# Splitting a mixture's second weights beside the second and third batch, and parking the halves in DRAM

**Profile.** One profiled execution on the slowest core, in us unless ns is written; L12 is line 12 of the kernel. 1 busy time (PEld: TensorE's weight loads), 2 busy tenths in 40 slices (PEclk: granted clock), 3 DMA queues, 4 the chain that ended last, 5 costly groups with the idle time before them and its releaser, 6 DMA issues.

```text
span 1127.2 us, 20531 instructions
## 1 busy us (share of the span) xinstructions
PE 959.3 (85%) x6831; PEld 580.4 (51%) x6831; DVE 745.4 (66%) x1945; ACT 482.6 (43%) x1058; POOL 279.1 (25%) x246
## 2 busy tenths in 40 slices
PE   6979799886987699999998776888989898876885
PEld 3646465654654477788884432233333333334664
DVE  5392759689688566666654476787676857554666
ACT  4354636343523444444441312446664667531322
POOL 1333716241303044434320001100010011112553
PEclk9999899998988899999999986769997987797998
DMA  9442020005236411111116674513082035242331
GB/s 300 145 131 113 1 76 1 19 13 156 57 126 190 133 49 49 44 54 49 49 39 189 112 170 67 94 31 67 20 120 50 3 101 144 94 150 76 89 98 32
DMA packets 70241, 98.66 MB, mean 88 GB/s; under 512 B 8796, under 2 KB 57183, under 8 KB 67712
## 3 DMA queue, kind: packets, MB, share of 16 engines
q1 hardware_dynamic: 60000, 61.67, 20.6%
q0 software_dynamic: 10144, 35.69, 11.7%
HBM read 71.04 MB, written 27.15 MB: 87 GB/s over the span
## 4 chain that ended last, share of the span: by engine, by line
PE 53%; DVE 29%; ACT 5%; DMA 4%; issue 4%; another core or an unknown queue 2%; POOL 1%; SPq 0%; DVEq 0%; POOLq 0%; ACTq 0%
PE pb L1026 10%; PE pb L1043 7%; DVE MX L1996 5%; PE pb L1133 4%; PE pb L1044 3%; PE pb L859 3%; PE pb L790 3%; PE pb L784 3%; PE pb L826 3%; PE pb L813 2%; PE pb L1157 2%; PE pb L1111 2%; PE pb L869 2%; ACT EX L1446 2%
## 5 line engine op out<-in xcount | busy, mean ns | idle before, releaser
L1389 ACT ACTIVATE m<-pb,b1m 128x128 f32<-128x128 f32 x404 | 115.0, 368 | 180.3 <-PE pb L1026 161.2
L1996 DVE TENSOR_REDUCE MX<-pb 128x1 f32<-128x512 f32 x256 | 158.5, 683 | 44.5 <-PE pb L1111 44.2
L1446 ACT ACTIVATE EX<-pb 128x512 f32<-128x512 f32 x256 | 137.1, 599 | 116.6 <-PE pb L1157 115.8
L1043 PE MATMUL pb<-w,mh 128*128 x404 | 151.0, 383 | 24.9 <-DVE ml L1901 24.6
L1026 PE MATMUL pb<-xt,w1h 128*128 128x128 f16 x1616 | 158.3, 222 | 1.9 <-issue 1.6
L1026 PEld LDWEIGHTS pb<-xt,w1h 128*128 x1616 | 121.8, 100 | 39.6 <-issue 4.2
L784 PE MATMUL pb<-identh 128*128 128x512 f16 x484 | 123.9, 412 | 14.0 <-DVE identh L1555 6.2
L1026 PE MATMUL pb<-xt,w1l 128*128 128x128 f16 x808 | 113.3, 222 | 0.3 <-issue 0.3
L1044 PE MATMUL pb<-w,ml 128*128 x404 | 110.9, 274 | 0.0
L1111 PE MATMUL pb<-KS,QS 48*128 48x512 f32 x256 | 70.5, 536 | 22.6 <-DVE MX L1996 12.1
L784 PEld LDWEIGHTS pb<-identh 128*128 128x128 f16 x484 | 49.0, 104 | 78.5 <-issue 22.1
(11 more groups left out here) (322 smaller groups left out, 1616.7 us busy)
## 6 DMA issues: line engine op xcount, KB each, us to landing
SR<-in_w1m SPq DMA_DIRECT2D x20, 512.0 KB, 5.2
SR<-in_w2m SPq DMA_DIRECT2D x14, 512.0 KB, 3.9
KS<-kd SPq DMA_DIRECT2D x48, 128.0 KB, 5.8
SRW<-in_w2m SPq DMA_DIRECT2D x10, 512.0 KB, 5.4
QS<-qd POOLq DMA_DIRECT2D x18, 256.0 KB, 10.0
kd<-KHL POOLq DMA_DIRECT2D x8, 512.0 KB, 6.4
vd<-VAB POOLq DMA_DIRECT2D x4, 1024.0 KB, 4.3
rows<-HL POOLq DMA_DIRECT2D x8, 512.0 KB, 4.0
```

The lines of the kernel that those rows point to most:

```text
L1043: pe.matmul(k.ap, h, M.w2[hc][:, bass.ds(regs[j] * 4, 2 * D)], start=hc == 0, stop=False)
L1389: ins = act.activation(M.m32[x % 2][:, h4, :], k.ap[:, h4 * TOK:(h4 + 1) * TOK], M.func, bias=M.b1[:, bass.ds(reg + 4 * g + h4, 1)], scale ...
L1446: act.activation(EX[m % len(EX)][:, i, :], k.ap, ACT.Exp, scale=0.25).then_inc(k.out, 1)
L1996: v.tensor_reduce(mx[:, t, 2 * s + j:2 * s + j + 1], k.ap, AX.X, ALU.max).then_inc(k.out, 1)
```

**Timings so far.**

| what | value |
|---|---|
| time, median of 3 runs | 1129.06 us (1114.64 to 1129.7) |
| profiled execution, its own time | 1129.38 us |
| its span in the profile | 1127.2 us |
| mean granted TensorE clock | 0.913 |
| busy: TensorE, VectorE, ScalarE, GpSimd | 959.3, 745.4, 482.6, 279.1 us |
| chain that ended last: TensorE, VectorE, ScalarE, DMA | 53%, 29%, 5%, 4% of the span |

**Task.**

```python
x = x + _L0_xattn_ref(_layernorm(x), ctx, ctx, ...)        # attention, then the dense layer W1, W2
# _L0_ffn_ref, on t = h.reshape(B * S, -1), h = x @ W_in + b_in
logits = t @ W_gate + b_gate
topv, topi = jax.lax.top_k(softmax(logits), 2)
route = jnp.zeros_like(probs).at[rows, topi].set(topv / sum(topv))
mid = relu(jnp.einsum('nd,edh->neh', t, W1) + b1)          # W1: 8 x 256 x 1024
eout = jnp.einsum('neh,ehd->ned', mid, W2) + b2            # W2: 8 x 1024 x 256
x = x + jnp.einsum('ne,ned->nd', route, eout) @ W_out + b_out
x = x + _L1_xattn_ref(...)
x = x + _L1_ffn_ref(...)                                    # second mixture, top 1
```

**Change tried.** The chunks of "p" are loaded and split in the second and third round of the loop (b = 1 and 2), with two source buffers `SR` and two buffers `PH` for the halves. Each chunk's halves are stored to DRAM (`w2_parked`). The loads of "m" start in the fourth round, once the parking is done. When the last dense layer is done, SyncE loads the eight blocks of 1 MB into place (`w2_loads`); the first `down` waits for the loads rather than for the split, and 24 filler products ahead of it go.

```diff
+        PH = [nc.alloc_sbuf_tensor_at(f"PH{i}", [128, 4, 2, D], F16, offset=o) for i, o in enumerate((SR_off + 8 * K, SZ.start + 12 * K))]
+        w2_parked = nc.dram_tensor("w2_parked", (8, 128, 2 * E * D), F16, kind="Internal").ap()
...
-                      p=(blocks(E0.w2h, E0.w2l, a["w2m0"]), SRW + SR, [4, 5, 3, 0, 1, 2, 4, 5, 3, 0, 1, 2, 0, 1, 2, 0]),
+                      p=([(src, PH[i % 2][:, :, 0, :], PH[i % 2][:, :, 1, :]) for i, (src, _, _) in enumerate(blocks(E0.w2h, E0.w2l, a["w2m0"]))],
+                         SR[0:2], turn(16, 2)),
...
-            sp1 = p["split"]("m")
+            sp1, parks = p["split"]("m"), p["split"]("p")
...
-                if b == 2:
+                if b == 1:
+                    next(parks)
+                if b == 3:
                     next(sp1)
...
-                      chain(pause(LATE[b]), islice(sp1, 16)) if b == 3 else None)
+                      (islice(parks, 20), parks, chain(pause(LATE[b]), islice(sp1, 16)))[b - 1] if b else None)
...
-            sp1 = chain(sp1, p["split"]("p"))
...
+            weave(sp1)
+            p["w2_loads"]()
             p["route"](R0)
             ex = p["experts"](E0)
             next(ex)
-            weave(sp1)
             weave(ex)
...  SyncE, split
+                if tag == "p":
+                    w.wait_ge(*lo_token("a"))
                 if tag == "m":
-                    w.wait_ge(sem("x1"), 1)
+                    w.wait_ge(*lo_token("p"))
+                    for i in range(2):
+                        w.wait_ge(sem(f"d_park{i}"), 16 * 8)
...
+                    if tag == "p":
+                        w.wait_ge(*lo_token("p", i))
+                        half = slice(i % 2 * 4 * 2 * D, (i % 2 + 1) * 4 * 2 * D)
+                        load(f"park{i % 2}", w2_parked[i // 2][:, half].rearrange("p (e x n) -> p e x n", x=2, n=D), PH[i % 2][:, :, :, :])
+                    yield
+
+            def w2_loads():
+                w.wait_ge(sem("x1"), NB)
+                for hc in (2, 3, 4, 5, 0, 1, 6, 7):
+                    if hc == 0:
+                        w.wait_ge(*lo_token("m"))
+                    if hc == 7:
+                        w.wait_ge(sem("d01"), 1)
+                    load("dn" + str(hc // 7), E0.w2[hc][:, :], w2_parked[hc])
...  TensorE, down
                     if j == 0:
-                        fill(eD, (24, 0)[L])
-                        w.wait_ge(*lo_token("po"[L]))
+                        if L:
+                            w.wait_ge(*lo_token("o"))
...
+                        if L == 0:
+                            w.wait_ge(sem(f"d_dn{hc // 7}"), 16 * (1 if hc == 7 else 7))
...  ScalarE, split
-                    if tag == "p" and i == 3:
-                        w.wait_ge(sem("x1"), NB)
+                    if tag == "p" and i >= 2:
+                        w.wait_ge(sem(f"d_park{i % 2}"), 16 * (i // 2))
...  VectorE, split and place
-                    if tag == "p":
-                        w.wait_ge(*c.last)
...
+                if r is R0 and b == 0:
+                    w.wait_ge(sem("d_park1"), 16 * 8)
```

More of the change, by code:

```diff
@@ L227, in build @@
         SR0 = [gz(f"SR0_{i}", 128, CH) for i in range(3)]
+        SR_off = FZ.at
         SR = [FZ(f"SR{i}", 128, CH) for i in range(3)]
@@ L239, in build @@
         b2m0 = nc.alloc_sbuf_tensor_at("b2m0", [128, E * D], F32, offset=WA.start)
-        SRW = [nc.alloc_sbuf_tensor_at(f"SRW{i}", [128, CH], F32, offset=WA.start + 4 * i * K) for i in range(3)]
+        PH = [nc.alloc_sbuf_tensor_at(f"PH{i}", [128, 4, 2, D], F16, offset=o) for i, o in enumerate((SR_off + 8 * K, SZ.start + 12 * K))]
+        w2_parked = nc.dram_tensor("w2_parked", (8, 128, 2 * E * D), F16, kind="Internal").ap()
         class Experts:
@@ L415, in build @@
                       m=(blocks(E0.w1h, E0.w1l, a["w1m0"]), SR + SRS, turn(8, 3) + [3, 4, 5, 0, 1, 2, 5, 0]),
-                      p=(blocks(E0.w2h, E0.w2l, a["w2m0"]), SRW + SR, [4, 5, 3, 0, 1, 2, 4, 5, 3, 0, 1, 2, 0, 1, 2, 0]),
+                      p=([(src, PH[i % 2][:, :, 0, :], PH[i % 2][:, :, 1, :]) for i, (src, _, _) in enumerate(blocks(E0.w2h, E0.w2l, a["w2m0"]))],
+                         SR[0:2], turn(16, 2)),
                       n=(blocks(E1.w1h, E1.w1l, a["w1m1"]), SR1, [2, 3, 4, 5, 0, 1, 2, 3]), o=(back_first(blocks(E1.w2h, E1.w2l, a["w2m1"])), SR2, [0, 1, 0, 1, 2, 3, 0, 1]))
         chunk_dma, chunk_at, slot_of, loaded_chunks, split_chunks = {}, {}, {}, {}, 0
-        for tag in "ampno":
+        for tag in "apmno":
             chunks, _, turns = splits[tag]
@@ L605, in fetch @@
                         w.wait_ge(sem("x1"), NB - 1)
-                    if tag == "p" and i < 3:
-                        w.wait_ge(*lo_token("m", (12, 13, 15)[i]))
-                    if tag == "p" and i == 3:
-                        w.wait_ge(sem("x1"), NB)
                     if tag == "n" and i == 4:
@@ L618, in fetch @@
                     load(slot_of[tag, i], shaped(buf, src), src)
-                ahead = 3 if tag in "mp" else 2 if tag == "o" else len(ring)
+                ahead = 3 if tag == "m" else 2 if tag == "o" else len(ring)
+                if tag == "p":
+                    w.wait_ge(*lo_token("a"))
                 if tag == "m":
-                    w.wait_ge(sem("x1"), 1)
+                    w.wait_ge(*lo_token("p"))
+                    for i in range(2):
+                        w.wait_ge(sem(f"d_park{i}"), 16 * 8)
                 if tag == "o":
@@ L636, in experts @@
                 if M.L == 0:
-                    w.wait_ge(*lo_token("p"))
+                    w.wait_ge(sem("x1"), NB)
                     load("b2", b2m0[:, :], a["L0_ffn_b2"].rearrange("e d -> (e d)").partition_broadcast(128))
@@ L768, in sync_program @@
                        load_v=load_v, maxima=maxima, attend_loads=attend_loads, attend=attend, wg_norm=lambda: M.skip(1), gate=gate,
-                       attend_done=attend_done, finish=finish))
+                       attend_done=attend_done, w2_loads=w2_loads, finish=finish))
         def tensor_program(pe):
@@ L1232, in tensor_program @@
                        load_v=lambda b: pause(1), maxima=maxima, attend_loads=nop, attend=attend, wg_norm=wg_norm, gate=gate,
-                       attend_done=nop, finish=nop))
+                       attend_done=nop, w2_loads=nop, finish=nop))
         def scalar_program(act):
@@ L1324, in split @@
                 yield
-                if tag == "p":
-                    w.wait_ge(*lo_token("m"))
                 for i, (_, hi, _) in enumerate(chunks):
-                    if tag == "p" and i == 3:
-                        w.wait_ge(sem("x1"), NB)
+                    if tag == "p" and i >= 2:
+                        w.wait_ge(sem(f"d_park{i % 2}"), 16 * (i // 2))
                     if tag == "m" and i == 8:
@@ L1332, in split @@
                         w.wait_ge(sem("h_lo"), NB)
-                    if tag == "p" and i == 12:
-                        w.wait_ge(*lo_token("p", 8))
                     w.wait_ge(*chunk_dma[tag, i])
```

**Outcome.** Slower: a run takes 1.4% more time than it did.

| what | before | after |
|---|---|---|
| time, median of 10 runs | 1129.21 us | 1142.89 us |
| ratio to before, 95% interval | | 1.0142 [1.0109, 1.0176] |
| profiled execution, its own time | 1129.38 us | 1147.67 us |
| its span in the profile | 1127.2 us | 1145.9 us |
| mean granted TensorE clock | 0.913 | 0.903 |

What follows compares the result with a forecast made beforehand. Bound by TensorE in the expert stage, its start hanging on the second weights' split. Gain 19 us (some 16 for the wait, 2.5 and 1 at the routing) less 9 us charged to the batches: 10 us less, 1119 us, between 1106 and 1133.

Steps and rivals of the forecast that it cites:

- What bounds the expert stage's start: Expert stage: TensorE sets the pace, but the first down product waits for the second weights' split; some 16 us go away.
- The routing's share of the gain: Routing: split products in VectorE's order between its steps; removing them gains 2.5 us before its last products, 1 us earlier.
- The loads in time: Hand-over to the experts: 8.4 MB of parked halves load in 28 us, back by 366 us with a few us to spare.
- I charge 9 us, about half of VectorE's share: Batches two and three: added products, stores and waits lengthen them by 9 us, of VectorE's 20 us of products.
- The strongest way to the other side: Batches: ScalarE and VectorE stall on parked-half stores, 2 us each over 16 chunks; 1162 us; slower by over 2% 0.05.

**Why the prediction was wrong.**

The prediction was 1119 us, 10 us faster, between 1106 and 1133. Measured were 1142.89 us against 1129.21, slower by 1.4%. The main cause of the outcome is that splitting the weights beside the second and third batch costs far more than the wait that it takes away. In the profiled executions the last dense layer ends 28.6 us later (351.04 against 322.45 us), and the start of the experts gives back only 14. With fourteen of the sixteen chunks left out it ends only 4.6 us later, so the loss is theirs. Most of it stays when they wait for nothing: with the split's products alone left in the engines' order, the last dense layer still ends 21.2 us later. The largest single part is VectorE's products: with fourteen of its sixteen cut short on top, the kernel took 1124.99 us against 1138.16. VectorE was 90% busy before in the stretch that loses most (30.74 of 34.1 us, from the third batch's attention output to the end of the second dense layer; it became 46.7 us).

- **What bounds the expert stage's start: right.** The prediction put the wait of the first down product for the split at some 16 us. (It took the tile transposed at 359.77 us for the first; it is the second, and the first had been transposed at 358.79.) The first down product started 22.1 us after the second gathered tile was transposed before (381.83 less 359.77) and 7.0 us after it now (398.26 less 391.24), 15.0 us less; up to the third tile's up products it is 16.9 us (28.76 against 11.86). With only two of the sixteen chunks split beside the batches the kernel took 1115.41 us, 1.1% faster than before: the gain was real.
- **The routing's share of the gain: too large.** The prediction counted 3.5 us for products of the split that stood between the routing's steps. 1.0 us came. Taking them from VectorE made its result ready at 379.6 us, but TensorE was then inside six filler products and took it up at 382.09. Before, these fillers lay beside the split. The timeline of TensorE after the change:

```profile
379.67 2.63 PE L802 MATMUL pb<-identh 128*128 128x512 f16 x6
382.09 0.24 PE L1010 MATMUL pb<-sel,V 128*128 128x39 f16 x1
```

- **The loads in time: right, with a cost that was not counted.** The down products never waited for the weights: of their 12.4 us of idle time 12.3 were for VectorE's low half of the hidden values. Three stretches of the change, each 5 us, have this DMA share and rate in their last two columns:

```profile
355.00:360.00 5.00, 2.12 (x11) 1.06 (x9) 4.55 (x23) 0.00 (x0) 0.00 (x0) 0.93 1.00 423
360.00:365.00 5.00, 4.31 (x21) 3.91 (x19) 2.78 (x3) 1.20 (x2) 0.00 (x0) 0.50 1.04 393
...
385.00:390.00 5.00, 2.24 (x10) 0.84 (x8) 0.60 (x2) 0.00 (x0) 3.47 (x4) 0.84 1.01 366
```

  But the last block of 1 MB and the bias, another 1 MB, were started at 384.2 and 384.6 us, in the same microseconds as the gathers of rows. The second gather landed after 6.55 us rather than 2.52, and 3.8 us of the gain were lost there. That the two belong together is read from the rows; no run moved the loads away.
- **The step that failed: "I charge 9 us, about half of VectorE's share."** This was the charge for the products, stores and waits that the change adds beside the batches, and it measured 28.6 us in the profiled execution. Half of the share was a guess with no row behind it, while the row that the prediction itself cited, VectorE busy 26.64 of 30 us, left 3.4 us free. (ScalarE's share was set as high as VectorE's, 20 us; its products take 1.06 us each, 17 us.) Three runs size the parts. With the fourteen of sixteen stores left out, the kernel took 1137.65 us, so the stores and their waits are some 5 us (7 at the last dense layer's end). With all products kept, but those of the first fourteen chunks freed of every load, store and wait for the other engine's half, it took 1138.16 us, no less, so the waits between the engines do not make the bulk of the loss. With VectorE's first fourteen products cut to 16 columns on top of that it took 1124.99 us, with ScalarE's cut instead 1134.13 us. Against 1138.16 us VectorE's products are thus worth 13 us by the times, 15 by the ratios and 9 at the last dense layer's end of the single profiled executions, where 14.7 us were cut from its busy time. ScalarE's are worth 4 to 7 us by the times and ratios and 2 us there, within the noise. These times come from several sets of runs with intervals of 0.3 to 0.6% to either side, 3 to 7 us. That VectorE's products cost more than ScalarE's is just clear of that; the sizes are loose.
- **A second effect that was not seen.** Between the third batch's attention output and the second dense layer's end VectorE's busy time grew from 30.74 to 41.38 us, by 10.6, though the six products there are 7.3 us. The rest is operations that took longer because they now ran beside GpSimd's: one of 0.17 us took 2.04 us, and four on one tile took 8.76 us together against 6.50 before (1.66 when GpSimd was still). In the kernel with VectorE's products but not ScalarE's, short operations of 0.16 us took up to 2.28 us. Two kernels with the same work on VectorE in this stretch, four of the six products cut in both, took 37.3 and 42.3 us for it. So a product's bill is not its length; it depends on what it pushes into GpSimd's bursts.
- **The strongest way to the other side: the right sign, in the main the wrong mechanism.** The prediction named stalls of ScalarE and VectorE on stores, 1162 us. ScalarE did wait 36.9 us for stores, and 11.7 us of two stores are on the chain that ended last. But with fourteen of the stores gone three quarters of the loss stayed (21.7 of 28.6 us), and ScalarE waited 29.5 us for its source chunks instead, whose loads wait for VectorE. Only in the stretch ahead of the third batch's attention output do the waits explain the loss: 9.5 us, 4.9 without the stores, 0.3 with none of these waits. There TensorE waited 4.57 us for ScalarE, which had waited 3.64 us for a store, and the next sixteen products took 9.47 us at a granted clock of 0.75; they took 7.13 us at 1.00 where only two chunks were split.

What stays open is how the loss divides between the two batches: with four of the third batch's chunks cut on both engines, and all else as in the kernel with no waits, it took 1132.94 us, and the last dense layer ended 2.4 us sooner, which does not single that batch out. Open too is why the kernel with no waits loses 4.1 us behind the second dense layer, where no product of the second weights lies and where the changed kernel loses 0.5.

**What to carry to other kernels.**

Where the receiving engine is near 90% busy and every engine runs in a fixed order, charge work that is moved there in full, not a share: here 14.7 us of it cost 9 to 15 us. Ask the receiving stage's row of busy times first, and add what the moved work pushes into another engine's bursts. And when a wait of tens of us appears on an engine, take the wait's cause away in an experiment before believing that it is the cost; here that was worth 5 to 7 of 28 us, as another wait took its place.

**What the runs showed of the hardware.**

- VectorE and GpSimd took turns in a way that hits the shortest operations hardest. A 128 x 4 operation of 0.16 us took 2.10, 2.20 and 2.28 us, each ending with the GpSimd operation of 2.17 to 2.35 us beside it. Four operations of 128 x 256, 1.66 us together when GpSimd was still, took 6.50 us in the kernel before and 8.76 us in the change.
- Loads of 1 MB with 8 KB per partition reached 423 and 393 GB/s in stretches of 5 us; the first 30 us of the kernel before, with mostly smaller transfers, had shown 297. The Trainium skill, page "SBUF — State Buffer", section "SBUF: two separate sides", gives about 436 GB/s as the peak of the DMA side; the trace stays just under it.
- From the third batch's attention output to the end of the second dense layer TensorE was busy 34.66 of 46.7 us in the change, at a granted clock of 0.85. Before it was busy 31.59 of 34.1 us at 0.95, and with two chunks only 30.11 of 34.1 us at 1.00.
- In the stretch ahead of it sixteen products of 128 x 512 took 7.13 us at a granted clock of 1.00. In the change they took 9.47 us at 0.75, right after TensorE had stood idle for 4.57 us, in which the clock was 0.50, the lower of its two levels.
